# One transformer block with modulated norms: the opening, up to the first mixing block, in another order

**Trace summary.** One profiled execution on the slowest core, in us unless ns is written; L12 is line 12 of the kernel. 1 busy time (PEld: TensorE's weight loads), 2 busy tenths in 40 slices (PEclk: granted clock), 3 DMA queues, 4 the chain that ended last, 5 costly groups with the idle time before them and its releaser, 6 DMA issues.

```text
span 344.5 us, 4875 instructions
## 1 busy us (share of the span) xinstructions
PE 331.4 (96%) x1828; PEld 284.2 (82%) x1828; DVE 214.1 (62%) x398; ACT 171.7 (50%) x327; POOL 103.2 (30%) x100
## 2 busy tenths in 40 slices
PE   4997999899999999999999999999999999999996
PEld 4856788788888887888888888889888888988885
DVE  4898779973666558986651658994533355254333
ACT  4799786746356576342634376342522222342230
POOL 0582697187989900313450000310000001000000
PEclk9999899999999999999999999999999999999999
DMA  7994000000000000000100000000100000001001
GB/s 265 396 422 168 0 0 2 0 3 0 1 2 1 2 0 0 0 2 0 63 1 2 1 0 2 0 0 2 61 2 0 0 3 0 2 1 61 2 0 61
DMA packets 6487, 13.15 MB, mean 38 GB/s; under 512 B 576, under 2 KB 4672, under 8 KB 5952
## 3 DMA queue, kind: packets, MB, share of 16 engines
q1 hardware_dynamic: 6176, 12.32, 9.6%
q10 hardware_dynamic: 288, 0.52, 0.5%
HBM read 10.75 MB, written 2.10 MB: 37 GB/s over the span
## 4 chain that ended last, share of the span: by engine, by line
PE 70%; DVE 11%; ACT 10%; POOL 4%; issue 4%; DMA 1%; DVEq 0%; POOLq 0%; ACTq 0%
PE out_ps L466 7%; PE out_ps L468 7%; PE out_ps L467 7%; PE up_ps L444 7%; PE gate_ps L445 7%; PE gate_ps L444 7%; PE gate_ps L449 7%; PE up_ps L449 6%; PE up_ps L445 6%; DVE k_sum L892 2%; PE tr_ps L337 2%; DVE up_ps L965 1%; PE gate_ps L312 1%; PE tr_ps L363 1%; DVE q_fm L911 1%
## 5 line engine op out<-in xcount | busy, mean ns | idle before, releaser
L965 DVE TENSOR_TENSOR up_ps<-up_ps,silu 128x512 f32<-128x512 f32 x64 | 44.5, 696 | 68.5 <-PE up_ps L449 67.5
L678 ACT ACTIVATE hid_hi<-up_ps 128x512 fp32r<-128x512 f32 x64 | 38.2, 597 | 62.0 <-DVE up_ps L965 62.0
L672 ACT ACTIVATE silu<-gate_ps 128x512 f32<-128x512 f32 x64 | 38.2, 597 | 56.0 <-PE gate_ps L449 55.9
L970 DVE TENSOR_TENSOR hid_lo<-up_ps,hid_hi 128x512 fp32r<-128x512 f32 x64 | 43.8, 684 | 26.4 <-ACT hid_hi L678 26.4
L466 PE MATMUL out_ps<-mix_down_hi,hid_hi 128*128 128x256 f32 x128 | 36.4, 284 | 0.3 <-DVE tok L943 0.3
L468 PE MATMUL out_ps<-ffn_down_hi,hid_lo 128*128 128x256 f32 x128 | 36.2, 283 | 0.0
L468 PE MATMUL out_ps<-mix_down_hi,hid_lo 128*128 128x256 f32 x128 | 36.2, 283 | 0.0
L467 PE MATMUL out_ps<-mix_down_lo,hid_hi 128*128 128x256 f32 x128 | 36.2, 283 | 0.0
L467 PE MATMUL out_ps<-ffn_down_lo,hid_hi 128*128 128x256 f32 x128 | 36.2, 283 | 0.0
L466 PE MATMUL out_ps<-ffn_down_hi,hid_hi 128*128 128x256 f32 x128 | 36.1, 282 | 0.0
L1188 POOL TENSOR_TENSOR v_fm<-v_fm,k_sum 128x512 f32<-128x512 f32 x6 | 8.6, 1427 | 70.5 <-DVE carry L901 70.5
(11 more groups left out here) (202 smaller groups left out, 772.7 us busy)
## 6 DMA issues: line engine op xcount, KB each, us to landing
ffn_up_raw<-wffn_up SPq DMA_DIRECT2D x2, 1024.0 KB, 16.0
out<-tok SPq DMA_DIRECT2D x8, 256.0 KB, 2.3
tok<-x SPq DMA_DIRECT2D x3, 512.0 KB, 20.5
mix_up_raw<-wmix_up SPq DMA_DIRECT2D x1, 1536.0 KB, 10.5
ffn_down_raw<-wffn_down SPq DMA_DIRECT2D x1, 1024.0 KB, 19.1
wqkv_raw<-wqkv SPq DMA_DIRECT2D x3, 256.0 KB, 5.2
mix_down_raw<-wmix_out SPq DMA_DIRECT2D x1, 768.0 KB, 11.7
wmod<-wmod SPq DMA_DIRECT2D x1, 768.0 KB, 13.1
```

Of the source, the lines that this page charges most:

```text
L672: nc.scalar.activation(silu[:, t % 2, :], gate_ps[t % 2][:, :], ACT.Silu).then_inc(silu_ok, 1)
L678: nc.scalar.activation(hid_hi[:, t % HS_SLOTS, :], up_ps[t % 2][:, :], ACT.Copy).then_inc(hid_hi_ok, 1)
L965: nc.vector.tensor_tensor(up_ps[t % 2][:, :], up_ps[t % 2][:, :], silu[:, t % 2, :], ALU.mult).then_inc(hid_ok, 1)
L970: nc.vector.tensor_tensor(hid_lo[:, s, :], up_ps[t % 2][:, :], hid_hi[:, s, :].bitcast(f32), ALU.subtract).then_inc(hid_lo_ok, 1)
```

**Starting point.**

| | us |
|---|---|
| median of 3 runs | 346.43 (346.40 to 346.54) |
| the profiled execution | 346.33 |
| span of the profiled execution | 344.5 |
| TensorE busy in the span | 331.4 |
| VectorE busy | 214.1 |
| ScalarE busy | 171.7 |
| GpSimd busy | 103.2 |
| ScalarE's last row of y_hi ends (starts at 38.91, takes 0.60) | 39.5 |
| first hidden tile's first matmul starts | 41.38 |

**Reference program.**

```python
mod = (_silu(c) @ wmod).reshape(1, 6, 1, -1)
sa, ca, ga, sb, cb, gb = (mod[:, n] for n in range(6))
ga, gb = (sign(g) * jnp.maximum(jnp.abs(g), 0.25) for g in (ga, gb))   # sign(0) = 1
h = _layernorm(x) * (1 + ca) + sa            # x: (1, 2048, 256)
x = x + ga * mix(h)
h = _layernorm(x) * (1 + cb) + sb
x = x + gb * ((_silu(h @ w_gate.T) * (h @ w_up.T)) @ w_down.T)

def mix(x):
    q, k, v = jnp.split(_rms(x) @ w_qkv.T, 3, axis=-1)   # w_qkv: (768, 256)
    q, k = _rms(q), _rms(k)
    w = jnp.exp(k)
    y = sigmoid(q) * (cumsum(w * v) / (cumsum(w) + 1e-6))
    u, g = jnp.split(y @ w_swiglu.T, 2, axis=-1)         # w_swiglu: (2048, 256)
    return x + u * silu(g) @ w_out.T
```

**Modification.** The loads: half of the first chunk's tokens go on ScalarE's queue, ahead of two modulation loads; the last three modulation vectors come right behind the third, the second chunk's tokens ahead of the mixing weights. TensorE: 13 filler matmuls at the start; all modulation work (columns, second gate) ahead of the first transposes; q f=1 ahead of v f=0; filler at two later places. ScalarE: copies of the columns and of the second gate moved up, most weight splits moved behind or between other steps. VectorE: the first gate is only copied, and GpSimd works it out; the second chunk's statistics come ahead of `take_h`; the scans and numerators are reordered. The first chunk's sum of weights (`k_sum0`) has a buffer of its own, so `k_fm` stays whole. GpSimd: the splits no longer wait for the first y_lo.

```diff
@@ -274,18 +276,17 @@
             sp.dma_start(c_sb[:, :], c_d).then_inc(c_in, 16)
             tok_v = x_d.rearrange("a (c t p) d -> p (a c) t d", p=P, t=TT)
-            for t in range(0, TT, 2):
-                sp.dma_start(tok[:, 0, t:t + 2], tok_v[:, 0, t:t + 2]).then_inc(tok_first_in[t // 2], 16)
+            sp.dma_start(tok[:, 0, 0:2], tok_v[:, 0, 0:2]).then_inc(tok_first_in[0], 16)
             for part in range(3):
                 sp.dma_start(wqkv_raw[:, part], wqkv_d[:, part]).then_inc(wqkv_in[part], 16)
                 if part == 0:
                     sp.dma_start(wmod[:, 2], wmod_d[:, 2]).then_inc(wmod_in[2], 16)
+                    sp.dma_start(wmod[:, 3:6], wmod_d[:, 3:6]).then_inc(wmod_in[3], 16)
+            sp.dma_start(tok[:, 1], tok_v[:, 1]).then_inc(tok_in[1], 16)
             sp.dma_start(up_raw[MIX][:, 0:2], wmix_up_d[:, 0:2]).then_inc(up_first_in, 16)
-            sp.dma_start(tok[:, 1], tok_v[:, 1]).then_inc(tok_in[1], 16)
             sp.dma_start(down_raw[MIX][:, 0:2], wmix_out_d[:, 0:2]).then_inc(down_first_in, 16)
             sp.dma_start(up_raw[MIX][:, 2:J], wmix_up_d[:, 2:J]).then_inc(up_rest_in, 16)
             sp.dma_start(down_raw[MIX][:, 2:J], wmix_out_d[:, 2:J]).then_inc(down_rest_in, 16)
-            sp.dma_start(wmod[:, 3:6], wmod_d[:, 3:6]).then_inc(wmod_in[3], 16)
...
                     products(tr_ps[f], part, f).then_inc(q0_full, 1)
                 else:
-                    if f == 1:
-                        pe.wait_ge(sum_free, 1)
+                    pe.wait_ge(*((sum_free, 1) if f == 1 else (gate_raw_ok, 1)))
                     products(v_bank(0, f), part, f).then_inc(v_full, 1)
             def sum_first(n, sq, sq_ok, bank):
+                if n == 0:
+                    pe.wait_ge(col_sb_ok, 1)
...
+            pe.wait_ge(consts, 1)
+            keep_warm(out_ps[0], WARM)
             pe.wait_ge(wide_ok, KD)
             modulation(1, 0, gate_ps[1], plus_one=True)
             modulation(0, 1, gate_ps[0])
-            modulation(2, 2, up_ps[1])
-            keep_warm(out_ps[0], 6)
-            pe.wait_ge(h_sum_ok, 1)
-            keep_warm(out_ps[0], 4)
+            modulation(2, 2, out_ps[1])
+            pe.wait_ge(wmod_in[3], 16)
+            modulation_column(3)
+            modulation_column(4)
+            pe.wait_ge(mod_ok, 1)
+            modulation(5, 3, out_ps[1], at=D)
+            keep_warm(tr_ps[1], 8)
             pe.wait_ge(ident_ok, 1)
             transit_h(0)
-            keep_warm(out_ps[0], 4)
+            keep_warm(up_ps[1], 4)
             project_first("k", 0)
             project_first("k", 1)
             sum_first(0, sq_k0, sq_k0_ok, out_ps[0])
             project_first("q", 0)
+            project_first("q", 1)
             project_first("v", 0)
-            project_first("q", 1)
             pe.wait_ge(h_ok, 2 * TT)
             sum_first(1, sq_q0, sq_q0_ok, gate_ps[0])
             project_first("v", 1)
-            pe.wait_ge(wmod_in[3], 16)
-            pe.wait_ge(mod_kept, 1)
-            modulation_column(3)
-            modulation_column(4)
-            modulation(5, 3, gate_ps[1])
             first_transposes_of_h1()
+            pe.wait_ge(v_used, 1)
+            keep_warm(out_ps[1], 5, ident)
             project("k", 1)
             project("q", 1)
+            keep_warm(up_ps[1], 7, ident)
             pe.wait_ge(ones_ok, 1)
             pe.wait_ge(col_sb_ok, 1)
             pe.wait_ge(gate_raw_ok, 1)
...
@@ -677,6 +684,7 @@
                     act.wait_ge(down_done, t - HS_SLOTS + 1)
                 nc.scalar.activation(hid_hi[:, t % HS_SLOTS, :], up_ps[t % 2][:, :], ACT.Copy).then_inc(hid_hi_ok, 1)
+            act.dma_start(tok[:, 0, 2:4], x_d.rearrange("a (c t p) d -> p (a c) t d", p=P, t=TT)[:, 0, 2:4]).then_inc(tok_first_in[1], 16)
             act.dma_start(wmod[:, 1], wmod_d[:, 1]).then_inc(wmod_in[0], 16)
             act.dma_start(wmod[:, 0], wmod_d[:, 0]).then_inc(wmod_in[1], 16)
...
@@ -696,45 +704,46 @@
             for t in range(TT // 2, TT):
                 last = nc.scalar.activation(hs_tok[:, t, :], h_of(0)[:, t, :], ACT.Copy, scale=h_rms[:, t:t + 1])
             last.then_inc(hs_ok, 1)
-            for part in (1, 2):
-                split_qkv_hi(part)
+            split_qkv_hi(1)
             take_h(0)
+            token_rstd(1)
+            act.wait_ge(col_ps_ok, 2)
+            nc.scalar.activation(col_sb[:, :], out_ps[0][:, 0:2 * KD], ACT.Copy).then_inc(col_sb_ok, 1)
+            act.wait_ge(mod_ps_ok, 4)
+            nc.scalar.activation(gate_tok[FFN][:, :], out_ps[1][:, D:2 * D], ACT.Copy).then_inc(gate_raw_ok, 1)
+            split_qkv_hi(2)
+            first_squares("k", 0)
+            first_squares("k", 1)
             act.wait_ge(up_first_in, 16)
             for j in range(2):
                 split_up_hi(MIX, j)
+            h_squares(1, (0, 1))
+            rms_factor(0, 0)
+            first_squares("q", 0)
+            h_squares(1, (2, 3))
+            exp_k(0)
+            first_squares("q", 1)
+            token_rms(1)
+            act.wait_ge(up_rest_in, 16)
+            split_up_hi(MIX, 2)
+            rms_factor(0, 1)
+            for j in (3, 4):
+                split_up_hi(MIX, j)
+            first_take_of_h1()
+            exp_q(0)
             for j in range(2):
                 split_down_hi(MIX, j)
-            first_squares("k", 0)
-            token_rstd(1)
-            first_squares("k", 1)
-            act.wait_ge(up_rest_in, 16)
-            for j in (2, 3):
+            recip_guess(0)
+            nc.scalar.preload_act_table_set(SILU)
+            for j in (5, 6):
                 split_up_hi(MIX, j)
-            rms_factor(0, 0)
-            first_squares("q", 0)
-            exp_k(0)
-            h_squares(1, range(0, TT // 2))
-            first_squares("q", 1)
-            h_squares(1, range(TT // 2, TT))
-            token_rms(1)
-            rms_factor(0, 1)
-            for j in range(4, J):
-                split_up_hi(MIX, j)
-            act.wait_ge(mod_ps_ok, 4)
-            nc.scalar.activation(col_sb[:, :], gate_ps[1][:, D:D + 2 * KD], ACT.Copy).then_inc(col_sb_ok, 1)
-            nc.scalar.activation(gate_tok[FFN][:, :], gate_ps[1][:, 0:D], ACT.Copy).then_inc(gate_raw_ok, 1)
-            first_take_of_h1()
-            exp_q(0)
-            for j in (2, 3, 4):
-                split_down_hi(MIX, j)
-            recip_guess(0)
             y_high(0)
-            nc.scalar.preload_act_table_set(SILU)
+            split_down_hi(MIX, 2)
             take_squares("k", 1)
             for t in range(NB * J + 1):
...
+                        split_down_hi(MIX, 3)
                         hi_tile(0)
+                        take_squares("q", 1, (1,))
                     if j == 1:
-                        for n in range(5, J):
+                        split_up_hi(MIX, 7)
+                        for n in (4, 5):
                             split_down_hi(MIX, n)
-                    if j == 3:
+                    if j == 5:
                         act.wait_ge(ffn_in, 48)
...
@@ -991,44 +1004,47 @@
             last.then_inc(stats_ok, 1)
             dve.wait_ge(mod_ps_ok, 1)
             dve.wait_ge(stats_ok, 1)
-            modulated_norm(0)
-            def gate_of(dst, src, tmp):
-                link(nc.vector.tensor_scalar(tmp, src, 0.0, 2.0, ALU.is_ge, ALU.mult))
-                link(nc.vector.tensor_scalar(dst, src, GATE_MIN, None, ALU.max))
-                link(nc.vector.scalar_tensor_tensor(out=dst, in0=src, scalar=-1.0, in1=dst, op0=ALU.mult, op1=ALU.max))
-                return nc.vector.scalar_tensor_tensor(out=dst, in0=tmp, scalar=-1.0, in1=dst, op0=ALU.add, op1=ALU.mult)
+            centre_and_scale(0)
+            finish_norm(0)
             dve.wait_ge(mod_ps_ok, 3)
-            gate_of(gate_tok[MIX][:, :], up_ps[1][:, 0:D], x2_fm[:, 0, 0:D]).then_inc(mod_ok, 1)
+            nc.vector.tensor_copy(gate_tok[MIX][:, :], out_ps[1][:, 0:D]).then_inc(mod_ok, 1)
             dve.wait_ge(h_rms_ok, 1)
             for t in range(TT // 2):
                 last = nc.vector.tensor_scalar(hs_tok[:, t, :], h_of(0)[:, t, :], h_rms[:, t:t + 1], None, ALU.mult)
             last.then_inc(hs_ok, 1)
+            dve.wait_ge(tok_in[1], 16)
+            for t in range(TT):
+                later(nc.vector.bn_stats(stats[:, t, :], tok[:, 1, t, :]))
+            settle()
+            for t in range(TT):
+                last = nc.vector.bn_aggr(mean_var[:, t, :], stats[:, t, :])
+            last.then_inc(stats_ok, 1)
             take_h(0)
             nc.vector.tensor_copy(mod_scale[:, :], gate_ps[1][:, 0:D])
             nc.vector.tensor_copy(mod_shift[:, :], gate_ps[0][:, 0:D]).then_inc(mod_kept, 1)
-            ln1_stats(1)
             dve.wait_ge(stats_ok, 2)
-            modulated_norm(1)
+            centre_and_scale(1)
+            finish_norm(1)
             for f in range(KD):
                 norm("k", 0, f)
+            for f in range(KD):
```

(95 more changed lines are left out.)

**Effect.** New time over old: 1.0049, so close to no change.

The change makes the kernel slower: 348.26 us (median of 20, 345.70 to 348.82) against 346.25 us (20, 346.06 to 346.54) for the kernel before, a ratio of 1.0049 with a 95% interval of 1.0038 to 1.0061. The profiled execution took 348.27 us, its span 346.5 us. The 20 executions fall into two groups, which the mean granted clock of TensorE (the share of its full speed that it is given) tells apart: 16 at 0.995 took 347.48 to 348.82 us, 4 at 0.998 to 1.0 took 345.70 to 346.49 us. The profile is of the first kind. The four took no longer than the kernel before, so the loss is seen only where the clock was lower.

What follows compares the result with a forecast made beforehand. TensorE's queue is nearly full from about 13 us, so the first mixing block's start plus a matmul stream sets the time. The block starts 2.9 us earlier; 346.4 less 3.0 gives 343.4 us, range 341.6 to 345.8.

Steps and rivals of the forecast that it cites:

- The start of the first mixing block sets the time: TensorE: time is this start plus a hardly changed matmul stream; start moves 2.9 us earlier than 41.38, nothing given back later.
- All modulation work is moved to where TensorE idles or runs filler: Columns and second gate, at 27.78 to about 30.4 us, go ahead of the first transposes; TensorE alone would win 2.6 us.
- VectorE ends y_lo, the low part of y, near 38.5 us: Chain to y: with copies, one split and the gate off it, y_lo ends near 38.5 us instead of 40.24.
- GpSimd's splits begin earlier and keep ahead: After the block's start: GpSimd splits begin earlier and should keep ahead of the tiles, so nothing is given back.
- TensorE could win perhaps 1 us more: TensorE at 30 to 40 us: clock granted 0.83, products taking 0.63 us instead of 0.40; perhaps 1 us of clock won.
- The strongest way to slower: Modulation weights (768 KB) and second chunk's tokens land late: opening 4 us later, y saves 2, about 348.4 us; slower 0.11.

**Why the prediction was wrong.**

The kernel was forecast at 343.4 us, 3 us faster, and took 348.26 us, 2 us slower. The main cause of the measured outcome is double, and both halves lie in the one chain that leads from the modulation to y. Eight filler matmuls ahead of the first chunk's transposes held TensorE for 3.42 us, 2.62 us of them with the tokens already written; with these fillers left out the kernel took 345.83 us, 2.4 us less. And GpSimd's splits and folds, moved beside VectorE's numerators and denominators, slow these by 2.5 us in sum (the second numerator beside GpSimd's product for y, which began 0.08 us ahead of it); with those splits and folds put behind GpSimd's product for y the kernel took 346.28 us, 2.0 us less. With both edits it took 344.34 us, below the 346.32 us of the kernel before, so what else the change does is a gain, and these two turned it into a loss.

TensorE's clock decides how large the first half is. In the profiled execution the granted clock fell to 0.50 under the eight fillers, which took 3.42 us; at 1.00, as with the fillers at the start left out, the same eight took 1.95 us. Of the 20 executions, the four that kept the clock (a mean of 0.998 or more) took 345.70 to 346.49 us, about the time of the kernel before, and the 16 at 0.995 took 347.48 to 348.82 us. So the 2 us above the kernel before stand beside the fall of the clock, and the 3 us that were forecast are missing even without it: there the eight fillers cost 1.2 us (345.18 us without them) and GpSimd's order 2.1 us (344.21 us with it put back). These are groups of two to five executions, and where in an execution the clock fell is seen only in the profiled ones.

- *The start of the first mixing block sets the time.* Right. In the profiled executions the first hidden tile moved, against the kernel before, by +2.68 us (the changed kernel), -0.28 (without the eight fillers), +0.76 (GpSimd's splits and folds later), +1.19 (without the 13 fillers at the start) and -2.18 (without the eight fillers and with GpSimd later), and the time by +1.94, -1.06, +0.48, +0.53 and -2.38 us: the same order, and within 0.8 us. Behind the first tile 0.2 to 0.8 us are won back: 0.7 to 0.8 with GpSimd's new order, 0.2 to 0.3 with its splits later. So some of what the later splits win ahead of the tile is lost behind it.

- *All modulation work is moved to where TensorE idles or runs filler, so it costs nothing there.* This step failed first. The stretch was counted as spare, and what the change puts into it was not added up: fillers to 7.02 us, the first modulation, the columns, a wait of 0.43 us for VectorE's copy of the first gate, the second gate, and 3.42 us of filler, one after the other. TensorE reached the transposes 3.57 us later than before, more than the 2.6 us that the move was to save behind 27 us; 1.1 us of this is that the tokens were written later, the rest the fillers behind them. The fillers were in the diff, and their price could be estimated from the kernel before: its 20 filler records at 10.04 us took 2.71 us, so 16 take some 2.2 us.

- *VectorE ends y_lo, the low part of y, near 38.5 us; GpSimd's splits begin earlier and keep ahead.* The second step that failed: GpSimd was looked at only for whether its results come in time, not for what it does to VectorE. y_lo ended at 44.29 us, where it ended at 40.23 before: 3.3 us from the late norm of k, and 2.5 us more in the numerators and denominators, less what the new order saved. With the eight fillers out and GpSimd's splits later it ended at 39.61 us and the first hidden tile started at 39.20, so the chain itself was sized 1.1 us too short (the tile 0.7 us). The sum is also off by a little: 41.38 less 38.5 is 2.9, and 3.0 was taken off.

- *TensorE could win perhaps 1 us more, since its clock would no longer dip between 30 and 40 us.* The dip went away there, as forecast (0.83 before, 1.00 after), but it was worth nothing, and another came elsewhere. Of the 30 executions of the kernel before beside the experiments, six had a mean granted clock of 0.999 or 1.0, so hardly a dip, and took 346.21 to 346.50 us, inside the spread of all (346.09 to 346.63). In the profiled one the chain of waits goes through y_lo and on to GpSimd's splits at 40.31 us, not through the products that the dip made longer. In the changed kernel's profiled execution a dip falls at 13 to 17 us, where TensorE is what the chain waits for, and there it counts, by the two groups above.

- *The strongest way to slower: late loads, which push the opening back by 4 us.* The size of the push was near (3.57 us at the transposes) by luck, since the mechanism was for the most part another. In the changed kernel's trace no wait of TensorE ahead of the transposes ends with a load (with the eight fillers out, one does, for 0.15 us, and with GpSimd later besides, for 0.40 us), and VectorE's statistics of the second chunk start at 14.23 us right behind the step before. Only the first modulation weights are later: without the fillers at the start, TensorE waits for them until 5.35 us, where it began at 4.31 us in the kernel before. That is 1 us of the delay at most.

**What to carry to other kernels.**

A stretch in which an engine idles has a length: before work is moved there, add up all that will stand in it, filler included, and compare the end with the moment when the next operand is ready. Of a filler in front of an instruction that the chain waits for, all is paid that is left when the operand is ready (here 2.62 of 3.42 us), and more when the clock falls under it (3.42 in place of 1.95 us). When work is moved on GpSimd, look at which VectorE steps will run beside it: a split that comes early enough can still cost more on VectorE than it saves. And when a kernel's executions fall into groups, compare like with like, since a median can lie between two groups.

**What the runs showed of the hardware.**

VectorE and GpSimd slow each other in some forms only. Beside GpSimd's tensor operations, a scan of 512 columns with both inputs in SBUF took 1.89 and 2.28 us in place of 1.27, a pair of steps with two SBUF inputs and a PSUM output 2.19 in place of 1.29; GpSimd's two splits took 3.44 in place of 2.52 us. Which of the two is slowed went by which began first, in the case where it can be told: where GpSimd's product of 512 columns began 0.08 or 0.09 us ahead of the scan (three profiled executions), the product took 1.28 or 1.29 us and the scan 2.28; where the scan began 0.21 us ahead (two), the scan took 1.28 us and the product 2.15 or 2.16. Steps with one input in PSUM were not touched: the q norm took 1.29 us beside GpSimd's scaling, the h_lo pair 1.28 us beside its splits. The Trainium skill, page "GPSIMD Engine Reference", section "1. Specifications", names the SBUF interfaces as shared with VectorE, with contention for instructions that have two SBUF inputs. The traces agree, and the sizes are those above.

Fillers at the start do not only raise the clock early. With 13 of them the eight matmuls of the first modulation took 1.99 us in place of 3.78 (lengths that are about one to two, as the levels of 2.4 and 1.2 GHz are; the granted clock reads 1.00 for both, so that the level differed is argued from the lengths). But then, in the profiled execution, behind one-column products from 10.28 us, an idle 0.43 us and the second gate, the granted clock fell to 0.50, the level of 1.2 GHz, between 14 and 16 us; 16 executions of 20 have its mean of 0.995. Without the 13, none of nine executions lost the clock, and the median was 1.26 us lower, though the four executions that kept it with the 13 were 0.7 us faster still. Without the eight later fillers five of ten lost it (0.990 to 0.994, lower than the 0.995 with them). What decides in a given execution was not found. One hint: of the four profiled executions with fillers at the start, the two in which these took 4.90 and 4.96 us kept the clock, and the two in which they took 5.57 and 5.91 us lost it; but the two that kept it also lacked the eight later fillers.
